# Taking the first half of a score product twice in 48 units of an attention kernel

## The edit

In `SCHEDULE`, `score.g` becomes `score2.g` for every g from 14 to 67, that is for all units of the second, third and fourth group. `score2` is `score` with `times` = 2: in a full unit the matmul of the first half is issued twice in a row, with the same weights, the same columns and the same place in PSUM; the second half is issued once. The six tail units among the 54 stay as they are (`rows` is 64 there), so 48 matmuls of 275 columns are added. Nothing else moves in the list.

```diff
-turn_w.1>6 a_norm.4 store_q.3 max.12 turn_x.4>7 move_w.1 max.13 exp.12 w_scale.2 score.14 low_d.3 exp.13 score.15
+turn_w.1>6 a_norm.4 store_q.3 max.12 turn_x.4>7 move_w.1 max.13 exp.12 w_scale.2 score2.14 low_d.3 exp.13 score2.15
...
-c_eps.1 x_turn.0>6 max.65 c_rstd.1 move_x.0 max.66 score.67 exp.65 gate.0.1>6 max.67 exp.66 load_attn.2 c_norm.1
+c_eps.1 x_turn.0>6 max.65 c_rstd.1 move_x.0 max.66 score2.67 exp.65 gate.0.1>6 max.67 exp.66 load_attn.2 c_norm.1
 score.68 x_max.1 exp.67 score.69 max.68 move_q.4 score.70 invert.3.1 max.69 exp.68 gate.0.0>7 scale_q.3.1 max.70
```

More of the change, by code:

```diff
@@ L78 @@
 load_feed.1 score.12 move_q.1 max.11 proj_q.3>7 exp.10 a_mean.4 a_eps.4 exp.11 w_max.2 a_rstd.4 score.13 take_q.3
-turn_w.1>6 a_norm.4 store_q.3 max.12 turn_x.4>7 move_w.1 max.13 exp.12 w_scale.2 score.14 low_d.3 exp.13 score.15
-turn_w.0>6 max.14 store_parts.3 move_normed.4 score.16 max.15 load_q.2 proj_k.4>7 exp.14 invert.0.1 max.16
-exp.15 scale_q.0.1 w_inverse.2 exp.16 score.17 scale_k.4 w_norm.2 score.18 load_v.2 max.17 take_v.4 score.19
-max.18 exp.17 weigh.0.0.0>7 max.19 exp.18 score.20 w_max.3 weigh.0.0.1 high.4 score.21 max.20 store_q.4 exp.19
@@ L83 @@
[L83 to L102, removed]
@@ L103 @@
-max.63 exp.62 score.64 x_quant_d.0 exp.63 max.64 score.65 move_w.5 invert.3.0 score.66 c_mean.1 exp.64 scale_q.3.0
-c_eps.1 x_turn.0>6 max.65 c_rstd.1 move_x.0 max.66 score.67 exp.65 gate.0.1>6 max.67 exp.66 load_attn.2 c_norm.1
+turn_w.1>6 a_norm.4 store_q.3 max.12 turn_x.4>7 move_w.1 max.13 exp.12 w_scale.2 score2.14 low_d.3 exp.13 score2.15
+turn_w.0>6 max.14 store_parts.3 move_normed.4 score2.16 max.15 load_q.2 proj_k.4>7 exp.14 invert.0.1 max.16
+exp.15 scale_q.0.1 w_inverse.2 exp.16 score2.17 scale_k.4 w_norm.2 score2.18 load_v.2 max.17 take_v.4 score2.19
@@ new lines @@
+max.18 exp.17 weigh.0.0.0>7 max.19 exp.18 score2.20 w_max.3 weigh.0.0.1 high.4 score2.21 max.20 store_q.4 exp.19
+weigh.0.0.2 rest_d.4 exp.20 weigh.0.0.3 load_k.2 max.21 weigh.0.0.4 middle.4 score2.22 w_scale.3 exp.21 score2.23
+w_inverse.3 low.4 max.22 move_sums.0.0 score2.24 w_abs.2 weigh.0.1.0>7 max.23 w_norm.3 exp.22 store_parts.4
+weigh.0.1.1 max.24 weigh.0.1.2 exp.23 w_max.5 load_feed.0 score2.25 weigh.0.1.3 exp.24 max.25 load_feed.2 weigh.0.1.4
+w_abs.3 w_floor.2 score2.26 w_scale.5 score2.27 exp.25 w_add.2 max.26 move_sums.0.1 invert.1.0 score2.28 exp.26
@@ new lines @@
+max.27 turn_q.2>7 store_sums.0 max.28 scale_q.1.0 score2.29 exp.27 w_take.2 max.29 exp.28 score2.30 w_max.4 exp.29
+score2.31 max.30 load_q.3 move_w.0 w_quant.2 load_q.4 max.31 exp.30 w_scale.4 w_floor.3 exp.31 score2.32 w_inverse.4
+score2.33 w_add.3 move_q.2 invert.1.1 max.32 score2.34 load_v.3 turn_w.2>6 max.33 exp.32 scale_q.1.1 max.34 exp.33
+score2.35 w_take.3 w_inverse.5 weigh.1.0.0>7 exp.34 max.35 move_w.2 load_k.3 weigh.1.0.1 exp.35 w_norm_d.4 weigh.1.0.2
+w_norm.5 w_abs.4 score2.36 score2.37 max.36 score2.38 w_quant.3 weigh.1.0.3 load_attn.0 max.37 exp.36 weigh.1.0.4
@@ new lines @@
+max.38 weigh.1.1.0>6 exp.37 score2.39 w_floor.4 exp.38 max.39 score2.40 w_add.4 weigh.1.1.1 move_sums.1.0 max.40
+exp.39 score2.41 weigh.1.1.2 max.41 exp.40 score2.42 residual.0 weigh.1.1.3 exp.41 max.42 w_take.4 score2.43 c_stats.0
+exp.42 score2.44 max.43 weigh.1.1.4 w_abs.5 max.44 score2.45 w_quant.4 turn_q.3>7 exp.43 c_mean.0 max.45 exp.44
+invert.2.0 score2.46 c_eps.0 w_floor.5 exp.45 scale_q.2.0 max.46 score2.47 move_sums.1.1 c_rstd.0 max.47 score2.48
+exp.46 turn_w.4>6 store_sums.1 max.48 exp.47 score2.49 c_norm.0 x_max.0 exp.48 score2.50 max.49 load_v.4 move_q.3
@@ new lines @@
+score2.51 max.50 exp.49 turn_w.3>7 max.51 exp.50 invert.2.1 score2.52 x_scale.0 scale_q.2.1 exp.51 x_inverse.0
+score2.53 max.52 move_w.4 load_k.4 score2.54 max.53 exp.52 weigh.2.0.0>6 max.54 exp.53 score2.55 x_norm_d.0 weigh.2.0.1
+max.55 x_abs.0 score2.56 move_w.3 w_add_d.5 weigh.2.0.2 exp.54 load_attn.1 weigh.2.0.3 max.56 exp.55 weigh.2.0.4
+w_take_d.5 weigh.2.1.0>7 move_sums.2.0 score2.57 exp.56 x_floor.0 score2.58 max.57 weigh.2.1.1 x_add.0 weigh.2.1.2
+max.58 residual.1 exp.57 score2.59 w_quant.5 exp.58 max.59 score2.60 weigh.2.1.3 max.60 exp.59 score2.61 x_take.0
@@ L105 @@
+weigh.2.1.4 c_stats.1 exp.60 max.61 score2.62 move_sums.2.1 max.62 score2.63 exp.61 turn_w.5>6 store_sums.2 turn_q.4>7
+max.63 exp.62 score2.64 x_quant_d.0 exp.63 max.64 score2.65 move_w.5 invert.3.0 score2.66 c_mean.1 exp.64 scale_q.3.0
+c_eps.1 x_turn.0>6 max.65 c_rstd.1 move_x.0 max.66 score2.67 exp.65 gate.0.1>6 max.67 exp.66 load_attn.2 c_norm.1
 score.68 x_max.1 exp.67 score.69 max.68 move_q.4 score.70 invert.3.1 max.69 exp.68 gate.0.0>7 scale_q.3.1 max.70
```

## The computation

```python
q = (x @ Wq + bq).reshape(b, h, dh, t)
k = (x @ Wk + bk).reshape(b, h, dh, t)
v = (x @ Wv + bv).reshape(b, h, dh, t)
attn = jnp.einsum('bhdt,bhds->bhts', k, v) * temperature
attn = jax.nn.softmax(attn, axis=-1)
out = jnp.einsum('bhdt,bhts->bhds', q, attn)
```

## Where the time went without the edit

| what | value |
|---|---|
| time, median of 3 runs (lowest to highest) | 153.2 us (152.29 to 154.65) |
| profiled execution, own time | 152.98 us |
| profiled execution, span of the slowest core (core 0) | 151.2 us |
| spans of the 8 cores | 147.3 to 151.2 us |
| busy share: TensorE, VectorE, ScalarE, GpSimd | 87%, 82%, 66%, 46% |
| `exp` (L875), 73 times, mean of one | 721 ns, then 205 ns for reading the sum |
| `max` (L1308), 73 times, mean of one | 717 ns |
| bf16 score products (L1129), 132 matmuls, mean of one | 303 ns |
| chain that ended last, by engine | TensorE 49%, VectorE 21%, ScalarE 18%, issue 9% |
| granted TensorE clock of core 0 in 40 slices of 3.78 us, in tenths of full speed (9 is 90% or more) | 9999965999999999559999999599999999999999 |

### One profiled run, no edit

How to read it: one execution, slowest core, us unless ns; L and a number is a source line. 1 busy time by engine, 2 the same in 40 slices (tenths; PEclk the granted TensorE clock), 3 DMA queues, 4 the chain that set the end, 5 groups by cost and what they waited for, 6 DMA issues and landing times.

```text
span 151.2 us, 2933 instructions; the slowest of 8 cores (147.3 to 151.2 us)
## 1 busy us (share of the span) xinstructions
PE 131.1 (87%) x934; PEld 75.0 (50%) x934; DVE 123.5 (82%) x247; ACT 99.2 (66%) x252; POOL 69.5 (46%) x88
## 2 busy tenths in 40 slices
PE   5994759997978986799967997999999998979991
PEld 5872535675553332343322333543665665647781
DVE  1538937989999999979999989697769999998911
ACT  0515556594989999878999899699752632552310
POOL 7996588009205359797932082042405433131200
PEclk9999965999999999559999999599999999999999
DMA  5952876799999741650011111100021000000111
GB/s 90 233 192 69 156 178 150 146 269 195 280 202 267 144 123 38 150 143 0 2 28 32 37 35 32 44 2 0 4 47 52 2 0 0 4 27 0 35 35 52
DMA packets 14069, 13.21 MB, mean 87 GB/s; under 512 B 2776, under 2 KB 12436, under 8 KB 14055
## 3 DMA queue, kind: packets, MB, share of 16 engines
q1 hardware_dynamic: 13105, 12.14, 33.6%
q10 hardware_dynamic: 950, 0.90, 3.0%
HBM read 9.72 MB, written 3.31 MB: 86 GB/s over the span
## 4 chain that ended last, share of the span: by engine, by line
PE 49%; DVE 21%; ACT 18%; issue 9%; POOL 0%; DVEq 0%; ACTq 0%; POOLq 0%
ACT probs L875 13%; PE ps L1143 11%; PE ps L1170 11%; PE ps L1129 10%; PE ps L1201 5%; DVE neg_max L1308 4%; PE ps L1011 3%; PE ps L968 3%; DVE steps_home L1253 3%; DVE scaled_home L1249 2%; DVE temp_home L457 2%; PE ps L1183 2%; PE ps L1047 1%; DVE a_normed L1227 1%; DVE temp_home L1351 1%
## 5 line engine op out<-in xcount | busy, mean ns | idle before, releaser
L875 ACT ACTIVATE probs<-ps,neg_max 128x549 f32<-128x549 f32 x73 | 51.9, 721 | 10.4 <-DVE neg_max L1308 9.5
L1308 DVE TENSOR_REDUCE neg_max<-ps 128x1 f32<-128x549 f32 x73 | 49.8, 717 | 7.2 <-PE ps L1129 7.0
L1129 PE MATMUL ps<-v_stack,k_stack 128*128 128x275 bf16 (+3 forms) x132 | 24.2, 303 | 6.8 <-ACT probs L875 6.3
L1143 PE MATMUL ps<-probs,q_scaled 128*32 128x275 f32 (+6 forms) x340 | 26.3, 407 | 0.8 <-ACT kvq L776 0.4
L1170 PE MATMUL ps<-w_gate_up_t,x_home 128*128 128x352 f32 (+2 forms) x80 | 24.1, 480 | 1.3 <-ACT x_home L776 1.3
L1129 PEld LDWEIGHTS ps<-v_stack,k_stack 128*128 128x128 bf16 (+1 forms) x132 | 8.4, 103 | 24.5 <-ACT probs L875 19.0
L1170 PEld LDWEIGHTS ps<-w_gate_up_t,x_home 128*128 128x128 f32 (+2 forms) x80 | 12.6, 179 | 9.3 <-ACT x_home L776 2.2
L1143 PEld LDWEIGHTS ps<-probs,q_scaled 128*32 128x32 f32 (+1 forms) x340 | 9.0, 112 | 13.2 <-issue 9.8
L875 ACT ACTIVATION_READ_ACCUMULATOR probs<-ps,neg_max 128x1 f32 x73 | 15.0, 205 | 0.0
L1201 PE MATMUL ps<-w_down_t,kvq_w_home 128*128 128x256 f32 (+5 forms) x72 | 12.6, 348 | 0.1
L1011 PE MATMUL ps<-kvq_w_home,a_normed_t 128*128 128x256 f32 x48 | 12.5, 397 | 0.0
(11 more groups left out here) (116 smaller groups left out, 214.0 us busy)
## 6 DMA issues: line engine op xcount, KB each, us to landing
w_raw<-w_rows_dram SPq DMA_DIRECT2D x4, 352.0 KB, 6.7
v_stack<-split_scratch SPq DMA_DIRECT2D x18, 68.6 KB, 3.8
k_stack<-split_scratch SPq DMA_DIRECT2D x18, 68.6 KB, 2.7
split_scratch<-kv_parts SPq DMA_DIRECT2D x3, 384.0 KB, 5.4
h_rows<-txt_dram SPq DMA_DIRECT2D x7, 128.0 KB, 4.7
kvq_w_home<-wkvq_dram ACTq DMA_DIRECT2D x3, 256.0 KB, 6.4
tok_w_home<-tok_wt_dram SPq DMA_DIRECT2D x2, 384.0 KB, 6.6
w_raw<-down_rows_dram SPq DMA_DIRECT2D x2, 352.0 KB, 7.4
```

The costliest lines, as they stand in the source:

```text
L875: act.activation(pt[:, g % PROBS, :], unit_scores(g), ACT.Exp, bias=negmax[:, qi % 2, n:n + 1], accum_out=zsum[:, qi % 2, n:n + 1]).then_i ...
L1129: mm = pe.matmul(bank(2 * slot + f, rows, o, o + s1 - s0, base), weights, columns, start=True, stop=True)
L1143: mm = pe.matmul(bank(b, 32, 0, s1 - s0, 32 * e), qs[lo:lo + k, s, c, j, :], pt[lo:lo + k, slot_of(qi, u), s0:s1], start=(c == 0), stop=(c ...
L1308: dve.tensor_reduce(negmax[:, qi % 2, n:n + 1], unit_scores(g), AX_X, ALU.max, negate=True)\
```

## Forecast, written ahead of the run

The prediction took units 14 to 67 as bound mostly by exp on ScalarE, in some stretches by TensorE's weigh and score products. 153.2 + 3.3 cost - 3.5 gain = 153.0 us, 8 in 10 between 150.0 and 156.0.

## Measured

Slower: a run takes 1.0% more time than it did.

| | before | with the first half taken twice |
|---|---|---|
| median of 7 runs (lowest to highest) | 153.25 us (152.29 to 154.65) | 154.57 us (154.38 to 154.68) |
| ratio to before, 95% interval | | 1.0105 [1.0067, 1.0143] |
| profiled execution, own time | 152.98 us | 154.53 us |
| spans of the 8 cores | 147.3 to 151.2 us | 149.5 to 152.7 us |

The change made the kernel 1.3 us (1.05%) slower.

A forecast was written before the change was run, and what follows sets the result against it.

The forecast's parts named there:

- That a matmul costs little where ScalarE sets the pace and much where TensorE does: In units 14 to 67, an added matmul costs little while ScalarE sets the pace, but goes into the time where TensorE does.
- The cost, 3.3 us: Units 14 to 67: about half of the score products' 5.9 us on the chain, 2.9 us, plus 0.4 us for waits.
- The gain, 3.5 us: Core 0's clock falls at 60 to 68 and 94 to 98 us both go, in the likeliest case; 2.6 us on average.
- the count: Of core 0's two later clock dips, one surely goes and the other more likely than not; the first, before unit 14, stays.
- the price: Core 0's two later dips are worth about 3.3 us together, from core differences of 1.7 and 1.6 us.
- The mechanism behind the gain: The clock fell after stretches where TensorE waited often between scores; more work in these gaps should keep it up.
- The way to the other side: Dips stay or move, all cost remains and TensorE's stretches grow: 156.8 us, 2.3% slower; slower by over 2% had chance 0.20.

## Review

### Why the prediction was wrong

The prediction had 153.0 us: a cost of 3.3 us and a gain of 3.5 us, which nearly cancel. The kernel took 154.57 us, 1.05% slower. The main cause of the slowdown: TensorE runs its steps in a fixed order, and between weigh steps it sets the pace, so the added matmuls there went into the time, and the clock gave back only half of that. With only the 21 repeats that stand between weigh steps, the kernel took 154.36 us (ratio 1.0103); with only the 27 others it took 152.46 us (ratio 0.9975). A dip below is a stretch in which the granted clock of TensorE falls to half; the slowest core of before had one at 20, 60 and 94 us each. From 40 to 103 us, the stretch that holds all added matmuls, the slowest core after took 65.42 us, where two cores of before with like dips took 63.2 us, 2.2 us less. The slowest core of before took 64.35 us there, because it had a dip at 94 us too. That dip did not come after the change, so 2.2 us of cost and 1.1 us of gain leave 1.1 us, most of the 1.3 us measured.

- That a matmul costs little where ScalarE sets the pace and much where TensorE does: held, with a smaller contrast than assumed. At the same clock the 21 between weigh steps cost 1.21 us of that stretch, 58 ns each, and the 27 others 0.57 us, 21 ns each.
- The cost, 3.3 us, half of the score products' share of one core's chain plus 0.4 us: too high. In the stretch it was 1.75 us on core 4, which had clock 0.988 in both, and 2.2 us on cores with a long dip at 60 us. Each added matmul has its full size where it stands on the chain, 0.12 us, 5.8 us for 48; the rest went into waits, of which the matmuls' waits for exp alone shrank by 1.9 us.
- The gain, 3.5 us, both later dips of the clock gone in the likeliest case: this is the step that failed, and it set the sign. The slowest core got back 1.1 us. One part of the error is the count. The dip at 94 to 98 us, in two cores of before, was in none after, but the dip at 60 us was only shortened in most cores (granted clock over 60 to 70 us 0.83 in six, where before seven had 0.66 to 0.71), and one core, the slowest, kept all of it with the early dip at 20 us besides. Since the metric is the slowest of eight cores, that one counts.
- The other part is the price. The prediction took it from spans: core 1 less core 3, 1.7 us, and core 3 less core 4, 1.6 us. In the stretch from 40 to 103 us, where the two dips lie, these cores took 64.37, 63.43 and 62.43 us, so 0.9 and 1.0 us apart; the rest of the spans' differences arose outside it. And core 4 had not lost the dip at 60 us, but had a shorter one. Between core 0, with both dips, and core 4 lie 1.9 us. So with both dips gone about 2 us was to be had in the kernel before, and about 2.5 us with the 1.54 us that the dip at 60 us cost after the change (65.42 us on a core with all of it, 63.88 us on one with none), not 3.5. Both are estimates from these rows.
- The timed executions say the same. In over half of those of before the slowest core had clock 0.944 and took about 151.4 us; cores of before with 0.954 took about 150.3 us. After, the slowest core always had 0.955, at about 152.7 us. So 1.1 us came back and 2.4 us was paid, which leaves the 1.3 us measured. Equal mean clocks can hide dips in different places, so these are readings of medians, not exact parts.
- That the time came out only 1.6 us from the forecast was partly luck: the cost was taken too high as well, by 1 us or more, and hid part of the error in the gain.
- The mechanism behind the gain was right for the dip at 60 us: more columns in TensorE's gaps hold the clock. The first half taken three times in all 48 units kept eight of eight cores at full clock from 60 to 70 us, and 16 added matmuls in units 26 to 35 alone kept four, and made the kernel faster by 0.6%; 48 added matmuls of only 32 columns left seven of eight at 0.66 to 0.70. The place was what mattered: repeats between weigh steps, where TensorE was busy anyway, left the mean clock at 0.962 (before 0.965), those elsewhere raised it to 0.978. The change put 21 of its 48 where they cost most and gave the mean clock nothing. For the dip at 94 us the mechanism is not shown. From 84 to 94 us the matmuls of cores 0 and 2 of before waited for exp alike, 0.5 us in all, and core 0 fell while core 2 did not.
- The way to the other side, no dip gone and 156.8 us, did not come true; the truth lay between the two.

What stays open: why the dip at 94 us went. With the added matmuls cut to 32 columns, cores at the lowest mean clock all but vanished too (1 of 88 values, before 22 of 184). And no run took the dip at 60 us away without adding TensorE work at the same time; what it costs is read only by comparing cores of one kernel.

### What to carry to other kernels

Work added to hold TensorE's clock is paid for where TensorE already sets the pace and holds the clock where it does not, so try it in the stretch of gaps right before the fall; here 16 matmuls there did better than 48 over the whole. Read what a clock dip is worth from the core that ends last: a dip that goes in seven of eight cores is worth nothing while the eighth keeps it. And read it inside the stretch where it lies, against a core without it: the spans of two cores also differ by what happened elsewhere, and waits behind a dip can make up for it. And don't price an added instruction by its line's share of the chain alone; look at who takes the chain over when it is not there.

### What the runs showed of the hardware

- The chain share of a line overstates a change to it. On core 4 at the same clock, the score products' share of the chain from 42 to 112 us went from 7.0% to 21.3%, about 10 us more of 70, while the stretch that holds all added matmuls grew by 1.75 us: the chain had moved over from ScalarE and VectorE, which were nearly as late.
- The clock fell from full to half (2.4 to 1.2 GHz) at about 60 us in every core of before, after TensorE had worked in weigh runs and short score products with waits for exp of at most 0.9 us at a time for the matmuls and 1.2 us for the weight loads (50 to 61 us). No long stop was needed. The Trainium skill, "TensorE: Matmul & The Clock Gate", section "Why this matters for your kernels", warns of idle gaps between bursts of matmuls; this trace shows that many short ones do it too, and with the first half taken three times in all 48 units no core fell there.
- The half clock lengthens a run of 24 weigh products from 1.80 to 2.88 us. The chain of the slowest core after the change:

```profile
65.73 2.88 PE ps L1143 x24
...
69.79 1.80 PE ps L1143 x24
```

- A second matmul with the same weights over the same place costs its columns and little else: 0.12 us for 275 columns and 0.03 us for 32.
- A short stretch at half clock does not always cost time. With 16 matmuls added in units 26 to 35, four cores with a granted clock of 0.83 from 60 to 70 us and four with 1.00 all took 62.85 to 62.91 us from 40 to 103 us: the waits behind the dip made up its 0.8 us. In the kernel before, the dip at 94 to 98 us cost 0.9 us (64.37 us on core 1, 63.43 us on core 3, with a dip at 60 us in both).
